# Feed-forward product read from PSUM until the mix, an fp32 second product, and a new order table, in a state-space, mixture-of-experts and feed-forward decoder layer

## The chip, the cores and the metric

The kernel runs on one core of a Trainium2 chip. The time is device time in microseconds of one execution; the median of three runs stands for a kernel. Engines are TensorE (PE; PEld is its weight load), VectorE (DVE), ScalarE (ACT), GpSimd (POOL) and SyncE (SP), which issues the DMAs.

## The reference, cut to what matters

The input x has 32 x 64 tokens of width 128, so 2048 tokens. Three residual blocks follow each other, each with a layer norm:

```python
x = layernorm(x + gelu(s4d_conv(x)))                       # state-space convolution along the 64 positions
h = relu(einsum('edi,bsi->bsed', proj_in, x))              # 8 experts, hidden width 256
o = einsum('eid,bsed->bsei', proj_out, h)
x = layernorm(x + einsum('bsei,bse->bsi', o, gate))        # gate: sum of ctx where the token id is e
hidden = x @ W1 + b1                                       # 128 -> 512
imag = w_imag * sin(theta + hidden * 0.1)
q = hidden + (cos(theta) * w_real + sin(theta) * w_imag) * imag * 0.1
x = layernorm(x + relu(q) @ W2 + b2)                       # 512 -> 128
```

## The kernel before, in words

The 2048 tokens are four groups g of GT = 512 tokens. A group goes through: the convolution (stage names mul_*, inverse, gelu, z1, stats1 to norm1), a turn to feature-major layout split in a high and a low fp32r part (xt_turn, xt_high, xt_low), then 16 mixture blocks n (8 experts, two halves of 128 hidden features), then the second norm and turn (o_evac, o_turn, z2, stats2, var2, rstd2, norm2, x2_turn, x2_high, x2_low), then four feed-forward blocks m of 128 hidden features, then y_evac, out_turn, z3, stats3 to norm3 and the store. There are 64 mixture blocks n and 16 feed-forward blocks m in all; m = 4g to 4g+3 belong to group g.

Products that need fp32 accuracy are made of three fp32r matmuls (`three`, lines 1006, 1007 and 1011: high x high, low weight x high, high weight x low). A mixture block is `first_product` (PE, three matmuls into one of HR = 3 banks), `gate_block` (DVE, relu times gate, line 844), `high` (ACT, line 560), `low` (POOL, line 435) and, LAG = 4 slots later, `second_product` (PE, three matmuls).

A feed-forward block is, in this order:

1. `f_first` (PE, three matmuls into bank 1 or 2). It waits until `f_hid` of block m - 2 has emptied the bank.
2. `f_turn` (ACT): phase in whole turns out of PSUM to SBUF, line 568. For the nine blocks not in ROUND_DVE also line 577, the rounding by adding 12582912; for the other seven the rounding is on DVE, line 853.
3. `f_hid` (ACT, line 582): the product plus b1 to SBUF; frees the bank.
4. `f_frac` (DVE, line 854): rounded minus turns, both in SBUF.
5. `f_sine` (ACT, line 587).
6. `f_mix` (DVE, line 861): sine times a constant plus hid, both in SBUF.
7. `f_high` (ACT, line 594, or POOL, line 459, for m = 11 to 13): relu rounded to fp32r.
8. `f_low` (DVE, line 871): the low part of the relu.
9. `f_second` (PE, three matmuls).

Each engine runs its own instructions in order. The order is one table of slots by hand: in slot t every engine issues its part of mixture block t and of each stage whose slot is t (SLOTS, plus LATE for single groups; F_STEP is the distance of feed-forward blocks). So a stage's slot sets what it stands behind on its engine; semaphores carry the data waits. The turns of all groups share one PSUM bank, `t_ps` (`before_read` makes a turn wait until the one before it is read). `keep_clock` (line 946) issues matmuls of no use: REST_SLOT and REST_LOW put 28 of them into the last slots. After slot 63 no mixture block is left; what follows is called the tail here.

Other stages named by the prediction, with lines: convolution multiply 758 and inverse 985 (PE); masks 738 (DVE); `gate_spread`, an fp32 matmul of 64 x 128 by 64 x 512, line 966 (PE); `xt_low` 794; `z2` 890; norm2 on DVE 782; norm3 on ACT 542; `o_evac` 601; `x2_high` 619; `x2_low` 904; `y_evac` 632; all turns 1015 (PE); rstd 425 (POOL).

Of the kernel before, what the change touches and what calls it, by code (L numbers as in the profile page):

```python
# [33 lines left out]
SLOTS = {  # L34

    "mul_ue": -13, "mul_uo": -11, "mul_ve": -9, "mul_vo": -8, "inverse": -7, "gelu": -7,
    "z1": -6, "stats1": -6, "var1": -5, "rstd1": -5, "norm1a": -4, "norm1b": -3,
    "xt_turn": -2, "xt_high": -2, "xt_low": -1,

    "o_evac": 19, "o_turn": 20, "z2": 21, "stats2": 21, "var2": 21, "rstd2": 21, "norm2": 23, "x2_turn": 25,  # L40
    "x2_high": 23, "x2_low": 26,

    "f_first": 27, "f_turn": 29, "f_hid": 30, "f_frac": 30, "f_sine": 31, "f_mix": 33, "f_high": 34,
    "f_low": 35, "f_second": 37,

    "y_evac": 51, "out_turn": 54, "z3": 53, "stats3": 56, "var3": 57, "rstd3": 59, "norm3": 60,
}
# [1149 lines left out]
```

## Time and profile before

| | |
|---|---|
| median of 3 runs | 213.53 us (212.05 to 214.72) |
| profiled execution | 213.42 us, span 211.5 us |
| PE busy | 174.8 us, 83% |
| DVE busy | 176.2 us, 83% |
| POOL busy | 144.9 us, 69% |
| ACT busy | 125.6 us, 59% |
| mean granted TensorE clock | 0.961 |

The span is the time from the first to the last instruction of the profiled execution; about 1.9 us lie around it. Busy shares are averages over the head (to about 37 us), the mixture phase (37 to 173 us) and the tail (173 to 211.5 us). Matmul ends are modelled: matmuls that follow each other without a gap start 0.23 us apart at the full clock though each is shown with 0.39 us, so it is the start times that tell how full PE is.

### The profile page before, as it was taken

What the parts mean: (1) busy time and instruction counts of PE and PEld (TensorE: products, weight loads), DVE (VectorE), ACT (ScalarE), POOL (GpSimd) and SP (SyncE); (2) the same over time, 40 slices, a digit from 0 to 9 for tenths busy, and PEclk for the clock granted to TensorE, in tenths of its full rate; (3) what the DMA queues carried; (4) which work ended last, traced back from release to release, by engine and by line L of the source; (5) the groups of instructions that cost most, each with busy time, mean ns of one, the idle gap of its engine ahead of it and who ended that gap; (6) DMA issues with size and microseconds to landing.
All of it is one profiled execution on the core that took longest, in us unless ns stands there. A gap on an engine that the chain in (4) does not pass through costs nothing.

```text
span 211.5 us, 2573 instructions
## 1 busy us (share of the span) xinstructions
PE 174.8 (83%) x716; PEld 116.4 (55%) x716; DVE 176.2 (83%) x379; ACT 125.6 (59%) x225; POOL 144.9 (69%) x141
## 2 busy tenths in 40 slices
PE   0786998899999894976999969999975998789650
PEld 0333535356374563652887858888854765456330
DVE  7899777498699899794568999998999787978991
ACT  5579322454426543234599479789546878649733
POOL 7799546987547999764869986989755981162422
PEclk9999559999999999999999999999999699999997
DMA  4990000028045005999800000000000010001002
GB/s 99 405 398 5 2 0 2 0 81 122 0 80 122 6 1 105 134 178 198 152 33 0 0 0 3 2 2 0 0 0 5 0 50 0 0 2 50 2 0 99
DMA packets 5502, 12.34 MB, mean 58 GB/s; under 512 B 472, under 2 KB 600, under 8 KB 5232
## 3 DMA queue, kind: packets, MB, share of 16 engines
q1 hardware_dynamic: 5488, 12.18, 23.8%
q8 instruction: 5, 0.08, 0.1%
q14 instruction: 9, 0.07, 0.1%
HBM read 11.09 MB, written 1.10 MB: 58 GB/s over the span
## 4 chain that ended last, share of the span: by engine, by line
DVE 21%; PE 20%; POOL 10%; issue 10%; ACT 3%; POOLq 0%; ACTq 0%; DVEq 0%
POOL hb_l L435 7%; PE bank L1011 6%; PE bank L1006 6%; PE bank L1007 5%; DVE scr L844 4%; DVE stat L763 3%; POOL rs L425 3%; DVE tbuf L854 2%; DVE tbuf L758 1%; DVE tbuf L861 1%; DVE act_l L871 1%; DVE scr L915 1%; DVE uv L758 1%; DVE scr L782 1%; DVE ppow L782 1%
## 5 line engine op out<-in xcount | busy, mean ns | idle before, releaser
L435 POOL TENSOR_TENSOR hb_l<-scr,hb_h 128x512 fp32r<-128x512 f32 x64 | 92.6, 1460 | 24.3 <-ACT hb_h L560 24.1
L560 ACT ACTIVATE hb_h<-scr 128x512 fp32r<-128x512 f32 x64 | 39.9, 629 | 41.5 <-DVE scr L844 41.3
L844 DVE SCALAR_TENSOR_TENSOR scr<-bank,gbuf 128x512 f32<-128x512 f32 x64 | 43.5, 684 | 18.5 <-PE bank L1011 15.8
L425 POOL TENSOR_TENSOR rs<-ve,nhalf 128x4 f32<-128x4 f32 x11 | 13.2, 1200 | 23.4 <-DVE ve L777 23.4
L1006 PE MATMUL bank<-xt_h,win_h 128*128 128x512 f32 x64 | 27.1, 423 | 0.5 <-ACT xt_h L553 0.5
L1011 PE MATMUL bank<-xt_l,win_h 128*128 128x512 f32 x64 | 25.7, 401 | 0.8 <-DVE xt_l L794 0.8
L1006 PE MATMUL bank<-hb_h,wout_h 128*128 128x512 f32 x64 | 25.6, 400 | 0.1
L1007 PE MATMUL bank<-xt_h,win_l 128*128 128x512 f32 x64 | 25.3, 396 | 0.0
L1011 PE MATMUL bank<-hb_l,wout_h 128*128 128x512 f32 x64 | 25.3, 395 | 0.0
L1007 PE MATMUL bank<-hb_h,wout_l 128*128 128x512 f32 x64 | 25.2, 394 | 0.0
L1006 PEld LDWEIGHTS bank<-xt_h,win_h 128*128 128x128 f32 x64 | 12.1, 190 | 11.1 <-issue 4.1
L854 DVE SCALAR_TENSOR_TENSOR tbuf<-scr,tbuf 128x512 f32<-128x512 f32 x16 | 15.6, 976 | 2.0 <-ACT scr L577 1.6
L738 DVE SCALAR_TENSOR_TENSOR gbuf<-gbuf 128x512 f32<-128x512 int32 x16 | 15.5, 974 | 0.3 <-issue 0.3
L861 DVE SCALAR_TENSOR_TENSOR tbuf<-tbuf,cff 128x512 f32<-128x512 f32 x16 | 14.6, 915 | 0.2 <-ACT tbuf L587 0.2
L871 DVE SCALAR_TENSOR_TENSOR act_l<-tbuf,act_h 128x512 fp32r<-128x512 f32 x16 | 13.4, 836 | 1.5 <-POOL act_h L459 1.4
L1011 PEld LDWEIGHTS bank<-xt_l,win_h 128*128 128x128 f32 x64 | 12.2, 190 | 4.0 <-DVE xt_l L794 1.2
L1006 PEld LDWEIGHTS bank<-hb_h,wout_h 128*128 128x128 f32 x64 | 12.3, 192 | 3.6 <-ACT scr L601 1.0
L946 PE MATMUL bank<-win_h 128*128 128x512 f32 x46 | 12.7, 414 | 1.6 <-ACT uv L493 1.6
L1007 PEld LDWEIGHTS bank<-hb_h,wout_l 128*128 128x128 f32 x64 | 12.3, 192 | 2.7
L1011 PEld LDWEIGHTS bank<-hb_l,wout_h 128*128 128x128 f32 x64 | 12.2, 190 | 2.7
L1007 PEld LDWEIGHTS bank<-xt_h,win_l 128*128 128x128 f32 x64 | 12.2, 191 | 1.9
L935 PE MATMUL bank<-xs,scr 64*128 64x512 f32 x32 | 10.7, 752 | 1.2 <-ACT tbuf L493 1.2
(188 smaller groups left out, 346.8 us busy)
## 6 DMA issues: line engine op xcount, KB each, us to landing
gbuf<-gates SPq DMA_DIRECT2D x6, 1024.0 KB, 12.4
xs<-in_x_dram SPq DMA_DIRECT2D x2, 512.0 KB, 5.0
gbuf<-in_w_in_dram SPq DMA_DIRECT2D x1, 1024.0 KB, 7.4
gbuf<-in_w_out_dram SPq DMA_DIRECT2D x1, 1024.0 KB, 10.5
out_dram<-scr SPq DMA_DIRECT2D x4, 256.0 KB, 2.5
gbuf<-in_gate_id_dram SPq DMA_DIRECT2D x1, 512.0 KB, 8.0
gbuf<-in_gate_w_dram SPq DMA_DIRECT2D x1, 512.0 KB, 8.8
scr<-in_w_dram SPq DMA_DIRECT2D x2, 256.0 KB, 10.7
```

The source lines that it names most:

```text
L425: tt(rs[o][:, :], ve[o][:, :], nhalf[:, :], ALU.pow).then_inc(s_power[k], 1)
L435: tt(hb_l[:, n % RING, :], gated[n % RING], hb_h[:, n % RING, :].bitcast(F32), ALU.subtract) \
L560: av(hb_h[:, n % RING, :], gated[n % RING], ACT.Copy).then_inc(S["hi"], 1)
L738: stt(mask[n % MR], ids[:, GT * a:GT * (a + 1)], float(e), gws[:, GT * a:GT * (a + 1)], ALU.is_equal, ALU.mult).then_inc(S["mask"], 1)
L844: stt(gated[n % RING], h_ps[n % HR], 0.0, gate_g[g % NGB][:, e * GT:(e + 1) * GT], ALU.max, ALU.mult).then_inc(S["gated"], 1)
L854: stt(turn[m % FB], whole[m % 2], ROUND, turn[m % FB], ALU.subtract, ALU.subtract) \
L861: stt(hid[f], turn[f], cff[:, f:f + 1], hid[f], ALU.mult, ALU.add).then_inc(S["mix"], 1)
L871: stt(act_l[:, m % AR, :], hid[m % FB], 0.0, act_h[:, m % AR, :].bitcast(F32), ALU.max, ALU.subtract).then_inc(S["al"], 1)
L946: mm(dst, win_h[:, 0:P], win_h[:, 0:GT], start=True, stop=True)
L1006: mm(dst, wh, vh, start=first, stop=False)
L1007: mm(dst, wl, vh, start=False, stop=False)
L1011: return mm(dst, wh, vl, start=False, stop=last)
```

## The change

- `hid`, `f_hid`, `f_turn` and the DVE rounding go. `f_whole` (ACT) writes the phase in turns, out of PSUM, to an int32 tile. `f_frac` (DVE) takes product times constant (PSUM) minus that integer (SBUF). `f_sine` gets its angle offset as a bias. `f_mix` reads the product again from PSUM. b1 is added in the relu (`f_relu`, ACT, all 16 blocks).
- `f_low`, the fp32r split of the relu and of W2 go. `f_second` is one fp32 matmul instead of three fp32r ones.
- The bank of a feed-forward product is held until `f_mix`: `f_first` of m waits for the mix of the block that had the bank last. F_BANK gives banks 1, 2, 1, 2, ..., and 1, 2, 4, 1 to the last group.
- In the last group the turns go to bank 6 and y to bank 0.
- The order table is written anew, in quarters of a slot (Q = 4): AT gives for each stage its place u for every group or block. Of the keep_clock matmuls from slot 70 on, 3 are left (REST).
- PARTS and MOE can cut a group into parts, but here each holds the four whole groups.

```diff
-SLOTS = {
-    ...
-    "o_evac": 19, "o_turn": 20, "z2": 21, "stats2": 21, "var2": 21, "rstd2": 21, "norm2": 23, "x2_turn": 25,
-    "x2_high": 23, "x2_low": 26,
-    "f_first": 27, "f_turn": 29, "f_hid": 30, "f_frac": 30, "f_sine": 31, "f_mix": 33, "f_high": 34,
-    "f_low": 35, "f_second": 37,
-    "y_evac": 51, "out_turn": 54, "z3": 53, "stats3": 56, "var3": 57, "rstd3": 59, "norm3": 60,
-}
-F_STEP = (4, 4, 2, 1)
-LATE = {
-    1: {"y_evac": 65, "out_turn": 67, "z3": 66, "stats3": 67, "var3": 71, "rstd3": 70, "norm3": 71},
-    2: {"mul_ue": 17, "mul_uo": 18, "mul_ve": 19, "mul_vo": 20, "inverse": 21, ...
-        "y_evac": 79, "out_turn": 82, "z3": 85, "stats3": 89, "var3": 90, "rstd3": 92, "norm3": 91},
-    3: {"mul_ue": 21, "mul_uo": 22, "mul_ve": 23, "mul_vo": 24, "inverse": 26, ...
-        "o_turn": 68, "z2": 68, "stats2": 68, "var2": 69, "rstd2": 69, "norm2": 70, "x2_turn": 73,
-        "x2_high": 71, "x2_low": 72, "f_first": 74, "f_turn": 76, "f_hid": 77, "f_frac": 77, "f_sine": 78,
-        "f_mix": 79, "f_high": 83, "f_low": 81, "f_second": 83, "y_evac": 91, "out_turn": 88, "z3": 91, ...
-}
+Q = 4
+AT = {
+    "mul_ue": (13, 68, 86),
+    "mul_uo": (21, 76, 78),
+    "mul_ve": (29, 75, 95),
+    "mul_vo": (33, 80, 86),
+    "inverse": (37, 89, 104),
+    ...
+    "xt_turn": (57, 114, 177),
+    "xt_high": (57, 114, 177),
+    "xt_low": (59, 123, 176),
+    "o_evac": (74, 135, 199, 265),
+    "o_turn": (83, 151, 210, 268),
+    "z2": (84, 148, 204, 283),
+    "stats2": (84, 151, 206, 283),
+    "var2": (85, 152, 213, 285),
+    "norm2": (93, 157, 216, 290),
+    "x2_turn": (102, 169, 229, 287),
+    "x2_high": (93, 161, 223, 282),
+    "x2_low": (99, 168, 232, 293),
+    "f_first": (109, 127, 141, 163, 178, 191, 205, 221, 237, 240, 255, 264, 292, 294, 298, 301),
+    "f_whole": (110, 122, 142, 157, 174, 189, 206, 222, 236, 238, 250, 264, 291, 295, 299, 304),
+    "f_frac": (115, 131, 144, 159, 179, 195, 214, 224, 243, 252, 261, 270, 293, 299, 300, 305),
+    "f_sine": (115, 134, 146, 165, 181, 197, 212, 226, 245, 248, 260, 273, 294, 298, 302, 306),
+    "f_mix": (126, 135, 154, 170, 188, 202, 216, 233, 247, 260, 263, 285, 296, 300, 304, 308),
+    "f_relu": (124, 140, 150, 172, 188, 204, 219, 235, 247, 260, 269, 278, 297, 301, 305, 309),
+    "f_second": (134, 150, 166, 182, 198, 215, 232, 246, 268, 271, 277, 289, 299, 303, 307, 313),
+    "y_evac": (177, 246, 290, 321),
+    "out_turn": (188, 254, 295, 316),
+    "z3": (187, 252, 293, 314),
+    "stats3": (191, 263, 302, 318),
+    "var3": (199, 268, 308, 323),
+    "rstd3": (195, 270, 312, 318),
+    "norm3": (212, 279, 311, 341),
+    ...
-        REST_SLOT = {70: 3, 72: 5, 78: 10, 87: 4}
-        REST_LOW = {9: 4, 12: 2}
+        REST = {281: 3}
+        F_BANK = (1, 2) * (FW // 2 - 2) + (1, 2, 4, 1)
...
-                if t == 15:
-                    weight_low(3, w2_l, w2_raw, w2_h, range(1))
...
+            def f_whole(m):
+                f = m % FB
+                act.wait_ge(S["fin"], m + 1)
...
+                if m >= 2:
+                    act.wait_ge(S["frac"], piece_free(2, m) + 1)
+                av(piece(whole, m), f_ps(m), ACT.Identity, bias=tbias[:, f:f + 1], scale=0.1 * INV_TWO_PI) \
+                    .then_inc(S["whole"], 1)
...
-                stt(turn[m % FB], whole[m % 2], ROUND, turn[m % FB], ALU.subtract, ALU.subtract) \
+                stt(f_cols(turn, m), f_ps(m), 0.1 * INV_TWO_PI, piece(whole, m), ALU.mult, ALU.subtract) \
                     .then_inc(S["frac"], 1)
...
-                stt(hid[f], turn[f], cff[:, f:f + 1], hid[f], ALU.mult, ALU.add).then_inc(S["mix"], 1)
+                stt(f_cols(turn, m), f_cols(turn, m), cff[:, f:f + 1], f_ps(m), ALU.mult, ALU.add) \
+                    .then_inc(S["mix"], 1)
...
+                if F_BANK[m] in F_BANK[:m]:
+                    pe.wait_ge(S["mix"], max(k for k in range(m) if F_BANK[k] == F_BANK[m]) + 1)
...
-                three(y_ps, w2_h[:, w], w2_l[:, w], act_h[:, r, :], act_l[:, r, :], f == 0, f == FB - 1,
-                      (S["al"], m + 1), REST_LOW.get(m, 0)) \
-                    .then_inc(S["fout"], 1)
+                mm(y_cut(p), w2_sb[:, w], piece(act_f, m), start=f == 0, stop=f == FB - 1).then_inc(S["fout"], 1)
```

Four places u make one old slot; u = 4t is the place of mixture block t.

## Rows read from the trace of the kernel before

**Rows 1.** The page, part 1: busy us, share of the span, instructions.

```profile
PE 174.8 (83%) x716; PEld 116.4 (55%) x716; DVE 176.2 (83%) x379; ACT 125.6 (59%) x225; POOL 144.9 (69%) x141
```

**Rows 2.** Windows: length, then busy (count) of PE, PEld, DVE, ACT, POOL, granted clock, DMA share.

```profile
37.00:90.00 53.00, 48.35 (x201) 28.20 (x201) 43.53 (x77) 23.02 (x40) 42.38 (x31) 1.00 0.36 65
90.00:173.00 83.00, 74.15 (x328) 57.85 (x327) 71.56 (x136) 58.24 (x104) 63.51 (x49) 0.98 0.20 39
173.00:211.50 38.50, 25.74 (x105) 16.74 (x105) 29.95 (x80) 24.10 (x45) 12.21 (x12) 0.96 0.06 21
```

**Rows 3.** Windows of 15 us in the mixture phase, same columns.

```profile
135.00:150.00 15.00, 15.00 (x69) 12.41 (x68) 13.92 (x21) 12.94 (x23) 13.38 (x9) 1.00 0.00 1
150.00:165.00 15.00, 11.47 (x52) 8.86 (x51) 14.93 (x33) 8.00 (x15) 9.44 (x7) 0.98 0.01 2
```

**Rows 4.** Waits of PE from 37 to 173 us: us in total, times, longest.

```profile
PE bank L1015 <- DVE scr L782: 3.0, 2, 1.8
PE bank L985 <- DVE scr L890: 2.6, 1, 2.6
PE bank L1011 <- DVE x_l L904: 2.2, 1, 2.2
PE bank L985 <- DVE x_l L904: 1.9, 1, 1.9
PE bank L1015 <- DVE ppow L782: 1.3, 1, 1.3
PE bank L1011 <- DVE xt_l L794: 0.8, 1, 0.8
```

**Rows 5.** Timeline of PE: start, us, line, operands; at both levels of the clock.

```profile
45.33 1.12 PE L966 MATMUL bank<-gbuf,scr 64*128 64x512 f32 x2
46.39 0.50 PE L1006 MATMUL bank<-xt_h,win_h 128*128 128x512 f32 x1
...
165.01 0.63 PE L1006 MATMUL bank<-hb_h,wout_h 128*128 128x512 f32 x1
165.43 0.63 PE L1007 MATMUL bank<-hb_h,wout_l 128*128 128x512 f32 x1
```

**Rows 6.** Groups of instructions of DVE: count, busy us, mean ns, idle before and releaser.

```profile
L844 DVE SCALAR_TENSOR_TENSOR scr<-bank,gbuf 128x512 f32<-128x512 f32 x64 | 43.5, 684 | 18.5 <-PE bank L1011 15.8 <-issue 1.9 <-ACT hb_h L560 0.7
L854 DVE SCALAR_TENSOR_TENSOR tbuf<-scr,tbuf 128x512 f32<-128x512 f32 x16 | 15.6, 976 | 2.0 <-ACT scr L577 1.6
L861 DVE SCALAR_TENSOR_TENSOR tbuf<-tbuf,cff 128x512 f32<-128x512 f32 x16 | 14.6, 915 | 0.2 <-ACT tbuf L587 0.2
L871 DVE SCALAR_TENSOR_TENSOR act_l<-tbuf,act_h 128x512 fp32r<-128x512 f32 x16 | 13.4, 836 | 1.5 <-POOL act_h L459 1.4
```

**Rows 7.** Timeline of DVE: a norm, the mix of m = 7, z2 of group 3, one fraction.

```profile
122.75 3.44 DVE L782 TENSOR_SCALAR scr<-scr,mv,rs 128x128 f32<-128x128 f32 x4
...
168.41 1.71 DVE L861 SCALAR_TENSOR_TENSOR tbuf<-tbuf,cff 128x512 f32<-128x512 f32 x1
...
181.64 0.69 DVE L890 TENSOR_TENSOR scr<-bank,xs 128x512 f32<-128x512 f32 x1
...
191.99 0.69 DVE L854 SCALAR_TENSOR_TENSOR tbuf<-scr,tbuf 128x512 f32<-128x512 f32 x1
```

**Rows 8.** Timeline of ACT: `f_turn` of m = 7, and the tail.

```profile
159.98 0.67 ACT L568 ACTIVATE tbuf<-bank,tbias 128x512 f32<-128x512 f32 x1
...
192.72 0.63 ACT L587 ACTIVATE tbuf<-tbuf 128x512 f32<-128x512 f32 x1
...
202.51 0.69 ACT L632 ACTIVATE scr<-bank,fc 128x512 f32<-128x512 f32 x1 [1.32 <-PE bank L1011]
```

**Rows 9.** Timeline of PE, tail.

```profile
173.12 0.50 PE L1006 MATMUL bank<-x_h,w_h 128*128 128x512 f32 x1 [0.50 <-ACT tbuf L582]
...
178.01 0.39 PE L1011 MATMUL bank<-hb_l,wout_h 128*128 128x512 f32 x1
...
179.77 0.63 PE L1015 MATMUL bank<-ident,scr 128*128 128x128 f32 x4 [0.93 <-ACT scr L601]
...
189.41 0.50 PE L1011 MATMUL bank<-x_l,w_h 128*128 128x512 f32 x1 [0.28 <-DVE x_l L904]
```

More of the change, by code:

```diff
@@ L212, in s4d_moe_ffn_decoder @@
             "oev ot z2 stats2 var2 rstd2 xn2 x2t x2h x2l "
-            "fin turn whole fev frac sine mix ah ahp al fout "
+            "fin whole frac sine mix relu fout "
             "yev yt z3 stats3 var3 rstd3 res resd")
@@ L259, in s4d_moe_ffn_decoder, with own, tiles_in, due @@
-        LAST_SLOT = slot("norm3", G - 1)
-        TB = 11
-        TE = 14
-        ROUND_DVE = (8, 9, 10, 12, 13, 14, 15)
+        def own(k, p):
+            return k + (PARTS[p][0] % 2 if k == 2 else 0)
+        def tiles_in(k, p):
+            return range(TG) if k == 0 else tiles_of(p)
+        FIRST = {stage: G - len(at) for stage, at in AT.items() if len(at) < G and stage not in ("consts", "w1_low")}
+        FIRST.update({"mask": MR, "spread": 3, "spread_copy": 3})
+        def due(stage, u):
+            return [i + FIRST.get(stage, 0) for i, at in enumerate(AT[stage]) if at == u]
@@ new lines, in f_relu @@
+                av(piece(act_f, m), f_cols(turn, m), ACT.Relu, bias=fc[:, 3 * FB + f:3 * FB + f + 1]) \
+                    .then_inc(S["relu"], 1)
+            for u in range(LAST + 1):
+                t = u // Q if u % Q == 0 else None
+                for p in due("o_evac", u):
+                    act.wait_ge(S["out"], NB * (min(p, len(MOE) - 1) + 1))
+                    if p >= 1:
+                        act.wait_ge(S["ot"], PARTS[p][0])
+                    av(cut(o_sb, p), o_part(p), ACT.Copy).then_inc(S["oev"], 1)
+                if t is not None and t < NM:
+                    high(t)
+                for e in due("spread_copy", u):
+                    gate_copy(e)
+                for i in due("rows", u):
+                    gate_rows(i // 2, i % 2)
+                for g in due("gelu", u):
@@ L633, in _ @@
[L633 to L635 removed]
+                for p in due("x2_high", u):
+                    act.wait_ge(S["x2t"], p + 1)
+                    if p >= 1:
+                        act.wait_ge(S["fin"], FB * PARTS[p][0])
+                    av(cut(x2_h, p), cut(turn_ps(p), p), ACT.Copy).then_inc(S["x2h"], 1)
+                for m in due("f_relu", u):
+                    f_relu(m)
```

443 lines of the change are left out of this document (209 added, 234 removed).

## The prediction

> **What bounds the kernel now.** I read the page's engine shares first. TensorE and VectorE are both 83% busy [rows 1], so the average names no bound. The windows by phase say more: in the mixture phase, 37 to 173 us, PE is busy 48.4 of 53 and 74.2 of 83 us, DVE 43.5 and 71.6, ACT 23.0 and 58.2, POOL 42.4 and 63.5 [rows 2]. Every mixture block has six matmuls that start 0.23 us apart at full clock, so a block costs PE 1.4 us whatever the others do. From 135 to 150 us PE has no idle time at all; from 150 to 165 us it is busy 11.5 of 15 and DVE 14.9 [rows 3]. So PE is the bound wherever it isn't stopped, and DVE is the engine that stops it. The waits of PE say where: for the norm before the second turn (3.0 us in two waits, 1.3 in a third), for the low part of x2 (2.2, and 1.9 before an inverse that shares the turn bank), for z2 (2.6), for the low part of xt (0.8) [rows 4]; one more, 0.5, is for `f_hid` to empty a bank [rows 9]. That is 12.3 us. After the 2.2 us stop the matmuls start 0.43 us apart (165.01, 165.43) [rows 5]: TensorE's clock was granted at 1.2 GHz. The mean of 0.98 over 83 us [rows 2] makes 83 x 0.02 / 0.5 = 3.3 us at the lower level, half of it lost, 1.7 us. In the tail, 38.5 us, no engine is full [rows 2]: there the chain of group 3 counts, each step waiting for the one before.
>
> **The change: the second product.** Three fp32r matmuls, 3 x 0.23 = 0.69 us, become one fp32 matmul. The trace has this form in the gate spread (line 966): two records from 45.33, and the next matmul starts at 46.39, so 1.06 us [rows 5]. It has 64 rows of weights where the new one has 128, but the same 128 columns and 512 moved columns; I take 1.06, with 0.8 to 1.3 as bounds. The Trainium skill ("FP8 and Floating Point Precision", TensorE Precision Notes) gives true fp32 four passes through the array; four starts 0.23 apart would be 0.92 us, and the sum below would be 1 us smaller. The measured row is taken. It runs against the change: PE, the bound of the phase, gets more work. In the new order eight second products (m 0 to 7, u up to 246) stand before the end of mixture block 63; in the old one seven did (block 7 stood at slot 65). So the phase takes 8 x 1.06 - 7 x 0.69 = **+3.6 us** (1.6 to 5.6) on PE, nothing hiding it.
>
> **What DVE loses.** `f_low` (16 x 836 ns, 13.4 us) goes. `f_frac` and `f_mix` have today both tensors in SBUF and take 976 and 915 ns on average, while `gate_block`, which reads PSUM and SBUF, takes 684 [rows 6]. The new forms read one of the two from PSUM, so I take 0.69 each: 16 x (0.29 + 0.23) = 8.3 us less. Without the seven roundings that is 21.7 of 176 us. The Trainium skill ("SBUF — State Buffer", Who interferes with whom) says that a DVE instruction with two SBUF inputs contends with GpSimd for a shared port pair, and one with at most one SBUF input doesn't. The long means of rows 6 agree. The norm of 3.44 us for four small instructions [rows 7] is such a case as well, and the change leaves its form as it is. ACT loses 16 `f_hid`, nine roundings and W2's split and gains three relus. POOL loses three relus and W2's low part. None of this is time by itself. It pays only through the waits of PE.
>
> **The waits in the mixture phase, one by one, with the new order.** The norm waits: norm2 of group 0 no longer stands behind a convolution multiply (u 92 then, 95 now), and x2_turn of group 1 moves from 164 to 169 behind one more mixture block (1.4) and a second product (1.06), more than its 1.8; norm2 of group 2 is four places earlier (216 for 220). I take 2.8 of 3.0 and 1.3 of 1.3. x2_low of group 2 stands where it stood, but DVE had 14.9 of 15 us there and has a third of its feed-forward instructions gone and the others shorter: 2.0 of 2.2, and with it the 1.7 of the low clock. x2_low of group 0 goes before two gate blocks (99 for 104): 1.4 of 1.9. The inverse of group 2 moves back by one block: 1.3 of 2.6. xt_low goes before gate block 15: 0.4 of 0.8. The bank wait: 0.5. Sum 11.4. PE's pace then runs into POOL's `low` and the ring of five, and into waits that the new order brings (below), so I leave 3.4 of it and take **-8.0 us** (-11.4 to -3). Net of the fp32 product the phase is 4.4 us shorter.
>
> **The tail.** To the end of block 63's second product (178.01 [rows 9]) three matmuls of a feed-forward second product go ahead of it today (0.7) and the bank wait (0.5) [rows 9]; both go: -1.2. From there to the third pass of block m = 12 (189.41 [rows 9]) o_evac, turn, z2, statistics, norm, turn, high and low part follow each other. The turn waited 0.93 for an evacuation that ACT began late [rows 9], and z2 began at 181.64 [rows 7], 1.2 us after the turn's end, for DVE had feed-forward work in front of it. In the new order o_evac (265) has nothing due behind it that it must follow except one `f_whole`, and z2 (283) stands ahead of the mix of m = 11 (285): -2.3. Then the last group: from 189.91 to y_evac at 202.51 [rows 8] are 12.6 us. New, from traced hand-overs of 0.72 us (fraction at 191.99, sine at 192.72 [rows 7, 8]): whole and fraction 1.45; then a period on ACT of sine (0.52), next whole to its fraction (0.72) and fraction to next sine (0.73), 1.97, three times, 5.9; sine, mix, relu of the last block 2.2; the fp32 product 1.15; 10.7, and y_evac behind norm3 of group 2 (311 before 321, four instructions) 0.7 more: 11.4, -1.2. The 9.0 us from y_evac to the end stay. That is -4.7 us; 25 of the 28 keep_clock matmuls are gone and the group's product has only three banks, so I take **-3.5 us** (-6 to +2).
>
> **New waits.** The product's bank is held until `f_mix`. Queued behind a waiting `f_first` on PE are mixture products, and DVE's gates wait for those. For m up to 8, 27 to 37 places lie between a block and the next in its bank, some seven blocks, which take 2.1 us each (136 us / 64), 14 us; from 7 to 9 it is 19 and from 8 to 10 it is 18 (237 to 255), 9.5 us. The turn instruction of m = 7 started at 159.98 [rows 8] and its mix ended at 170.12 [rows 7], 10.1 us. I take nothing for the first, and 0.6 or so for the others, within the 3.4. The turn o_turn of groups 1 and 2 (151, 210) now stands on PE behind the place where DVE wants it (148, 204): DVE idles up to 3.4 us (four matmul triples and a turn) with a gate block queued behind, but PE has three product banks to go on with. Nothing, if DVE has the slack computed above; 2 us if not. The head to 37 us is left as it is.
>
> **Sum.** 213.4 (profiled: span 211.5 and 1.9 around it, equal to the median 213.5) + 3.6 - 8.0 - 3.5 = **205.5 us**, 3.8% less.
>
> **Rivals.** *Half the gain* (0.24). The waits are the ends of chains (norm, turn, high, low) whose length the port sets (3.44 [rows 7]), and the freed DVE time falls where PE ran at its own pace, as from 135 to 150 us. Then PE gets back 4 us, pays 3.6, and the tail gives 3: 210 us. For it: 15 whole us without idle time; against it: four of the waits are moved apart in the order itself.
>
> *The clock falls in the tail* (0.12). Without the keeping matmuls PE stops for an us or two between x2_turn and the last products. At 1.2 GHz a fp32 product takes 2.1, a triple 1.3 (0.43 each [rows 5]); on the chain lie x2_turn, one triple, the last product, the last turn, +2.6, and PE's period of triple and product, 3.4, takes the place of ACT's 1.97 three times, +4.3: 212.4 us. Against it: the new PE work between x2_turn and y_evac is 8 of 12 us, and an early stop of 2.6 us did not lower the clock [rows 2, 4]. The Trainium skill ("TensorE: Matmul & The Clock Gate", A second HAM failure mode) says that micro-idles between groups of matmuls make the clock oscillate; by that rule the 212.4 would come out.
>
> *Slower: DVE stays the late engine in group 2* (0.11). Its place is u 216 to 264. If DVE remains full there, whole to mix takes 10.1 us as for m = 7, and 18 places are 4.5 blocks, 7.5 us at 1.66 a block (between PE's own 1.4 and today's 2.1, for I count on shorter stops): PE waits 2.6 us for a bank at each of m = 9, 10 and 11, +7.8, with one stretch at the lower clock, +1.7, and the waits of this stretch (1.3, 2.2, 1.7, 0.5) aren't recovered, +5.7: 205.5 + 15.2 = 220.7 us. It decides from the point where whole to mix is longer than 4.5 blocks. For it: rows 3; against it: three of DVE's four feed-forward instructions there become shorter or go.
>
> *The change doesn't make the form it names*: were the fp32 product 0.7 us and the low clock absent, 201; I count it in the forecast's range.
>
> **How the numbers follow.** Forecast 0.53, its own range 200.5 to 209.5. A measurement of this kernel can tell about 2% from no change, so the border is 209.3. Faster by over 2%: forecast 0.51, half gain 0.09, clock 0.02: 0.62. Slower by over 2% (217.8): 0.10. Within: 0.28. The range takes in half gain and clock, and leaves out the slow rival and the bounds' far end: 199.5 to 213.5.
>
> **What would show it.** Two records per second product with the next matmul 1.06 us after the first; line of `f_frac` and `f_mix` at 0.69 us with no long ones; the PE waits of rows 4 sum to 4 us or less; the last matmul of block 63's second product near 172.4 instead of 178.0 (-4.4 - 1.2), and 31.2 instead of 33.5 us from there to the end; clock at full to the last turn. The prediction is wrong if PE waits for `f_mix` before `f_first`, if PE stands at turns of groups 1 and 2 as before, or if fp32 products take 2 us in the tail.

## The result, and the profile after

The changed kernel takes **199.84 us** (median, 199.35 to 200.1) against 213.42 for the kernel before in the same rounds: a ratio of 0.936, with 0.930 to 0.942 as the 95% interval, so 6.4% less. The prediction was 205.5 us with 199.5 to 213.5 around it. The sign and the mechanism held; the size fell short by 5.7 us. The range held by 0.3 us only, and the result lies 0.7 us outside the range that the prediction gave for its forecast alone (200.5 to 209.5).

The page of the changed kernel, its engine shares and its costliest groups:

```profile
span 198.0 us, 2433 instructions
...
PE 170.0 (86%) x675; PEld 109.1 (55%) x675; DVE 154.8 (78%) x357; ACT 114.1 (58%) x202; POOL 130.9 (66%) x137
...
L898 DVE SCALAR_TENSOR_TENSOR tbuf<-tbuf,consts,bank 128x512 f32<-128x512 f32 x16 | 11.9, 743 | 4.7 <-ACT tbuf L618 4.7
L891 DVE SCALAR_TENSOR_TENSOR tbuf<-bank,scr 128x512 f32<-128x512 f32 x16 | 11.0, 686 | 2.8 <-ACT scr L611 2.8
```

Against [rows 1] DVE has lost 21.4 us of work and PE 4.8; PE is now the fullest. The fraction (line 891) takes 686 ns where it took 976, the mix (line 898) 743 where it took 915 [rows 6]. The chain that ended last was made of 21% DVE and 20% PE before, and is made of 57% PE now.

Three cuts of the span serve for all kernels below: the start of the first and of the last of the 64 `gate_block` instructions on DVE, and the end. What lies between the first two is called the **phase** here, what follows the last one the **tail**. The line's instructions, grouped (ns min/median/max, first and last start), before and after:

```profile
L844 DVE SCALAR_TENSOR_TENSOR scr<-bank,gbuf x64: 674/684/693, 37.5 to 172.3; 128x512 f32<-128x512 f32 x64
```

```profile
L883 DVE SCALAR_TENSOR_TENSOR scr<-bank,gbuf x64: 672/681/693, 37.9 to 163.8; 128x512 f32<-128x512 f32 x64
```

The phase went from 134.8 to 125.9 us (-8.9), the tail from 39.2 to 34.2 (-5.0), the head from 37.5 to 37.9 (+0.4): -13.5, the whole difference of the spans.

**The phase.** The windows of the changed kernel (the columns of [rows 2]), the last one a stretch of the tail:

```profile
37.00:90.00 53.00, 50.68 (x210) 29.69 (x209) 45.84 (x86) 23.53 (x41) 41.46 (x30) 1.00 0.34 64
90.00:163.00 73.00, 71.30 (x310) 53.97 (x310) 57.05 (x120) 49.69 (x89) 55.12 (x47) 1.00 0.22 46
163.00:198.00 35.00, 21.50 (x76) 11.92 (x74) 21.14 (x66) 21.14 (x37) 7.52 (x10) 0.87 0.06 23
182.00:187.00 5.00, 4.64 (x8) 1.46 (x6) 4.59 (x15) 3.70 (x7) 1.01 (x1) 0.66 0.01 2
```

From 90 to 163 us PE is busy 71.3 of 73, with the clock at its full level. DVE has 16 us to spare there, where it had 11.4 of 83 [rows 2]. The waits of PE in the phase, all that the trace puts above 0.1 us:

```profile
PE bank L1014 <- DVE scr L919: 1.5, 1, 1.5
PE bank L1035 <- DVE scr L883: 0.8, 2, 0.5
PE bank L995 <- DVE gbuf L772: 0.7, 1, 0.7
PE bank L1035 <- ACT xt_h L593: 0.5, 1, 0.5
PE bank L1043 <- DVE scr L818: 0.3, 1, 0.3
PE bank L1014 <- DVE x_l L933: 0.2, 1, 0.2
PE bank L1043 <- DVE ppow L818: 0.2, 1, 0.2
```

Without the mask (line 995) that is 3.5 us; PE's waits without the masks were 11.8 before [rows 4]. The norm waits of 3.0 and 1.3 are 0.3 and 0.2, though the norm itself is no faster. The second norms of groups 0 and 1 on DVE's timeline, four small instructions each:

```profile
89.07 1.11 DVE L818 TENSOR_SCALAR scr<-scr,mv,rs 128x128 f32<-128x128 f32 x4
...
118.32 4.00 DVE L818 TENSOR_SCALAR scr<-scr,mv,rs 128x128 f32<-128x128 f32 x4
```

Group 1's took 3.44 in [rows 7] and takes 4.00 here; it now stands where PE doesn't wait for it.

**The second product.** PE's timeline at the second product of one feed-forward block:

```profile
154.31 1.02 PE L1128 MATMUL bank<-acts,w_sb 128*128 128x512 f32 x2
154.76 0.79 PE L1035 MATMUL bank<-xt_h,win_h 128*128 128x512 f32 x1
155.40 0.39 PE L1036 MATMUL bank<-xt_h,win_l 128*128 128x512 f32 x1
```

The next matmul is shown from 154.76, inside the product, and the one after it from 155.40. At a spacing of 0.23 the first of them occupies PE from 155.17, so the fp32 product takes 155.17 - 154.31 = **0.86 us**. E7 below, which issues the product twice, has two of them directly behind each other, 0.85 us apart.

**The tail.** PE's timeline again; the first line is the end of the last mixture block's second product, 176.96 the third pass of the product of m = 12, and the rest the stop ahead of its fp32 product and the matmuls behind it:

```profile
168.61 0.39 PE L1039 MATMUL bank<-hb_l,wout_h 128*128 128x512 f32 x1
...
176.96 0.50 PE L1039 MATMUL bank<-x_l,w_h 128*128 128x512 f32 x1
...
181.25 1.13 PE L1128 MATMUL bank<-acts,w_sb 128*128 128x512 f32 x2 [1.97 <-ACT acts L627]
...
182.60 0.63 PE L1036 MATMUL bank<-x_h,w_l 128*128 128x512 f32 x1
183.03 0.63 PE L1039 MATMUL bank<-x_l,w_h 128*128 128x512 f32 x1
```

The 178.01 of [rows 9] is 168.61 now, and 189.41 is 176.96: from one to the other 8.35 us for 11.4. After a stop of 1.97 us the matmuls start 0.43 us apart (182.60, 183.03), and the mean granted clock of 182 to 187 us is 0.66: 5 x 0.34 / 0.5 = 3.4 us at 1.2 GHz. ACT in the same stretch:

```profile
177.50 0.69 ACT L611 ACTIVATE scr<-bank,consts 128x512 int32<-128x512 f32 x1 [0.36 <-PE bank L1039]
...
181.11 0.70 ACT L618 ACTIVATE tbuf<-tbuf,consts 128x512 f32<-128x512 f32 x1
181.72 0.67 ACT L611 ACTIVATE scr<-bank,consts 128x512 int32<-128x512 f32 x1
182.63 0.72 ACT L627 ACTIVATE acts<-tbuf,fc 128x512 f32<-128x512 f32 x1 [0.24 <-DVE tbuf L898]
183.25 0.71 ACT L618 ACTIVATE tbuf<-tbuf,consts 128x512 f32<-128x512 f32 x1
...
189.09 0.67 ACT L665 ACTIVATE scr<-bank,fc 128x512 f32<-128x512 f32 x1
```

The sines (line 618) start 2.14 us apart; whole, relu and sine fill that time but for 0.24 us. So ACT with its exchange with DVE sets the pace of the last group, as the prediction had it (1.97, the relu not counted), and not PE. From first whole to y_evac it is 177.50 to 189.09, 11.6 us.

### The profile page after: what moved, and what is told of

It is laid out like the page before. It is cut to its first block, busy times and chain, and to the rows that moved or that the text cites. A ratio compares the mean times of both kernels' runs of the same rounds, so it can differ in the third digit from the quotient of the medians.

```text
span 198.0 us, 2433 instructions
## 1 busy us (share of the span) xinstructions
PE 170.0 (86%) x675; PEld 109.1 (55%) x675; DVE 154.8 (78%) x357; ACT 114.1 (58%) x202; POOL 130.9 (66%) x137
## 4 chain that ended last, share of the span: by engine, by line
PE 57%; DVE 18%; ACT 11%; issue 8%; POOL 4%; ACTq 0%; POOLq 0%; DVEq 0%
PE bank L1035 12%; PE bank L1039 11%; PE bank L1036 11%; PE bank L995 5%; PE bank L1014 4%; PE bank L1128 3%; DVE scr L883 3%; PE bank L964 3%; PE bank L975 3%; POOL hb_l L483 2%; PE bank L1043 2%; ACT tbuf L534 2%; DVE uv L792 2%; POOL rs L472 2%; DVE tbuf L792 2%
## 5 line engine op out<-in xcount | busy, mean ns | idle before, releaser
L483 POOL TENSOR_TENSOR hb_l<-scr,hb_h 128x512 fp32r<-128x512 f32 x64 | 86.7, 1375 | 23.4 <-ACT hb_h L601 23.1
L883 DVE SCALAR_TENSOR_TENSOR scr<-bank,gbuf 128x512 f32<-128x512 f32 x64 | 43.0, 683 | 9.8 <-PE bank L1039 7.9
L1035 PE MATMUL bank<-xt_h,win_h 128*128 128x512 f32 x64 | 29.9, 467 | 1.4 <-DVE scr L883 0.8
L472 POOL TENSOR_TENSOR rs<-ve,nhalf 128x4 f32<-128x4 f32 x11 | 11.4, 1041 | 29.1 <-DVE ve L812 27.9
L1035 PE MATMUL bank<-hb_h,wout_h 128*128 128x512 f32 x64 | 25.1, 393 | 0.0
L1128 PE MATMUL bank<-acts,w_sb 128*128 128x512 f32 x32 | 17.4, 635 | 3.0 <-ACT acts L627 3.0
L627 ACT ACTIVATE acts<-tbuf,fc 128x512 f32<-128x512 f32 x16 | 11.5, 719 | 10.5 <-DVE tbuf L898 10.4
L898 DVE SCALAR_TENSOR_TENSOR tbuf<-tbuf,consts,bank 128x512 f32<-128x512 f32 x16 | 11.9, 743 | 4.7 <-ACT tbuf L618 4.7
L891 DVE SCALAR_TENSOR_TENSOR tbuf<-bank,scr 128x512 f32<-128x512 f32 x16 | 11.0, 686 | 2.8 <-ACT scr L611 2.8
L618 ACT ACTIVATE tbuf<-tbuf,consts 128x512 f32<-128x512 f32 x16 | 11.4, 714 | 2.4 <-DVE tbuf L891 2.4
## 6 DMA issues: line engine op xcount, KB each, us to landing
scr<-in_w_dram SPq DMA_DIRECT2D x1, 256.0 KB, 11.8
```

What stands on the lines that cost most here:

```text
L472: tt(rs[o][:, c], ve[o][:, c], nhalf[:, c], ALU.pow).then_inc(s_power[k], 1)
L483: tt(hb_l[:, n % RING, w], gated[n % RING][:, w], hb_h[:, n % RING, w].bitcast(F32), ALU.subtract) \
L618: av(f_cols(turn, m), f_cols(turn, m), ACT.Sin, bias=sbias[:, f:f + 1], scale=TWO_PI_SAFE) \
L627: av(piece(act_f, m), f_cols(turn, m), ACT.Relu, bias=fc[:, 3 * FB + f:3 * FB + f + 1]) \
L883: stt(gated[n % RING][:, w], h_ps[n % HR][:, w], 0.0, gate_g[g % NGB][:, e * GT + a * P:e * GT + b * P], ALU.max, ALU.mult).then_inc(S["ga ...
L898: stt(f_cols(turn, m), f_cols(turn, m), cff[:, f:f + 1], f_ps(m), ALU.mult, ALU.add) \
```

## The experiments

All twelve kernels ran beside the kernel before. Phase and tail are cut as above, from each kernel's profiled execution; they are the better measure of a cause, because the head takes 35.6 to 37.9 us for reasons that no edit touches. Between kernels whose heads differ, a phase can be compared to about 1 us (last section).

| kernel | us | ratio (95%) | span | phase | tail |
|---|---|---|---|---|---|
| before | 213.4 | | 211.5 | 134.8 | 39.2 |
| after | 199.84 | 0.936 (0.930 to 0.942) | 198.0 | 125.9 | 34.2 |
| E1 new forms, old order | 212.5 | 0.995 (0.991 to 0.999) | 211.0 | 131.0 | 44.4 |
| E2 before, fp32 second product | 211.6 | 0.994 (0.990 to 0.998) | 209.4 | 132.7 | 39.4 |
| E3 after, three passes, all blocks | 215.0 | 1.009 (1.005 to 1.014) | 214.3 | 136.1 | 40.6 |
| E3b three passes, m 0 to 7 | 208.9 | 0.982 (0.975 to 0.988) | 207.0 | 136.6 | 34.6 |
| E4 after, clock kept in the tail | 199.6 | 0.935 (0.930 to 0.941) | 197.7 | 126.2 | 34.2 |
| E5 after, product copied out | 203.9 | 0.956 (0.951 to 0.961) | 201.4 | 128.4 | 37.2 |
| E7 after, product issued twice | 204.6 | 0.960 (0.955 to 0.966) | 202.2 | 131.9 | 34.4 |
| E9 after, old order until 236 | 205.7 | 0.966 (0.959 to 0.972) | 202.8 | 132.8 | 34.2 |
| E10 new order, old-like forms | 221.3 | 1.039 (1.033 to 1.046) | 218.9 | 140.8 | 42.5 |
| E11 E3b, products one block later | 204.6 | 0.960 (0.954 to 0.966) | 202.4 | 130.4 | 36.2 |
| E12 before, places moved | 216.3 | 1.014 (1.007 to 1.022) | 214.4 | 138.1 | 39.2 |
| E13 after, inverse moved | 201.6 | 0.945 (0.939 to 0.950) | 200.5 | 128.5 | 34.4 |

**E1: the new forms in the old order.** AT holds the old places times four, 22 of the keep_clock matmuls are in; forms and F_BANK are the new ones.

```diff
-    "mul_ue": (13, 68, 86),
-    "mul_uo": (21, 76, 78),
+    "mul_ue": (12, 68, 84),
+    "mul_uo": (20, 72, 88),
     ...
-        REST = {281: 3}
+        REST = {280: 3, 288: 5, 312: 10, 348: 4}
```

> The new forms (PSUM reads, int32 turns, fp32 second product, b1 in the relu) in the old order: every stage at its old slot, only f_first of m = 11 moved behind out_turn of group 1 so that the longer hold of its bank can't lock up, and 22 of the 28 keeping matmuls. Theory (PE is the bound, its stops at the turns were both late DVE work and bad places in the order, each about half of the gain): DVE relief alone closes the waits for the low part of x2 (2.2 plus 1.7 of low clock) and a part of the norm waits, and the tail loses f_low and f_hid: 206 us. Rival 'the forms do it all': 200 to 202 us, as the changed kernel. Rival 'the order does it all': 212 to 214 us, as before.

The phase is 3.8 us shorter than before and the tail 5.2 longer. Together that is 1.4 us more; the time is 0.5% less only with the head of the profiled execution, 1.9 us shorter, so the 0.5% can't be put down to the forms. In the phase the stop of 2.2 us for the low part of x2 is gone with its low clock, and of the 4.3 us for norms 2.6 are left; those for z2 (2.7), for the low part of x2 of group 0 (1.9) and for the low part of xt (0.8) stand as in [rows 4]. The waits of PE from 166 us to the end, and its timeline at the longest of the three stops on the mix:

```profile
PE bank L1035 <- DVE tbuf L898: 6.7, 3, 3.3
```

```profile
170.56 0.80 PE L1035 MATMUL bank<-x_h,w_h 128*128 128x512 f32 x1 [3.33 <-DVE tbuf L898]
171.15 0.63 PE L1036 MATMUL bank<-x_h,w_l 128*128 128x512 f32 x1
171.58 0.63 PE L1039 MATMUL bank<-x_l,w_h 128*128 128x512 f32 x1
```

`f_first` waits 6.7 us in three goes for the mix of the block that had its bank, because the bank is now held that long; after the longest stop the matmuls start 0.43 us apart. This is the mechanism of the slower rival, with its low clock, in the tail. The new forms don't pay by themselves in the order that was made for the old ones.

**E2: the fp32 product alone, on the kernel before.**

```diff
-        act_h, act_l = sb("act_h", [P, AR, GT], F32R), sb("act_l", [P, AR, GT], F32R)
+        acts = sb("acts", [P, AR, GT])
     ...
-            def f_low(m):
     ...
```

(`f_low` and W2's split go, and `f_second` is one fp32 matmul.)

> The kernel before with one part of the change: the second product is one fp32 matmul, W2 isn't split, f_low is gone; f_hid, f_turn, roundings, order as before, keeping matmuls before the relu's wait. Theory: PE pays 7 x (0.86 - 0.69) = 1.2 us in the mixture phase, by the 0.86 us that the product took in the trace of the changed kernel, DVE loses 13.4 us of work, which shortens some of PE's stops, and four steps of 0.7 us go from the tail where DVE was queued: 209 to 211 us. Rival 'fp32 costs more than it frees': 214 to 216 us. Rival 'f_low was DVE's trouble, and all of it': 204 us or less.

The phase is 2.1 us shorter, the tail the same, and the time 0.6% less (0.2 to 1.0). The prediction's two terms pull against each other here: seven products at 0.17 us more each on PE, and 13.4 us less on DVE. DVE's relief wins, though little.

**E3 and E3b: three passes in the changed kernel.** E3 brings `f_low` and the three fp32r matmuls back for all blocks, with b1 left out; E3b for m = 0 to 7 alone, the ones in the phase, with b1 left out in those.

```diff
+    "f_low": (131, 147, 163, 179, 195, 212, 229, 243, 266, 269, 276, 288, 298, 302, 306, 310),
     ...
-                mm(y_cut(p), w2_sb[:, w], piece(act_f, m), start=f == 0, stop=f == FB - 1).then_inc(S["fout"], 1)
+                three(y_cut(p), w2_h[:, w], w2_l[:, w], act_h[:, m % AR, :], act_l[:, m % 2, :], f == 0, f == FB - 1,
+                      (S["al"], m + 1)).then_inc(S["fout"], 1)
```

> The changed kernel with one part undone: all second products are three fp32r matmuls again, with a split relu (f_low on DVE, placed between relu and product), W2 split in the head and on GpSimd; b1 is left out of the relu and its low part. New order and PSUM forms stay. Theory (PE paces the mixture phase at 0.86 a fp32 product against 0.69): the phase is 8 x 0.17 = 1.4 us shorter, the tail 0.7 to 1 us longer by f_low on the last chain: 199 to 199.5 us. Rival 'f_low on DVE is what stopped PE before': the phase gets 2 us or more longer, 202 to 204 us.

> As the run with three passes, but only for m 0 to 7 (groups 0 and 1, inside the mixture phase); groups 2 and 3 keep the fp32 product. b1 is left out of m 0 to 7. Theory: phase 1.4 us shorter, tail as in the changed kernel: 198.4 us. Rival 'DVE has no room for f_low': 201 us or more. Rival 'a third engine or the ring of gated tiles takes over when PE is lighter': 199.8 us, no change.

Both missed by far: 215.0 for 199 to 199.5, 208.9 for 198.4. The rivals that DVE has no room for `f_low` had the sign right, and in E3 were too small as well (202 to 204). E3's tail is 6.4 us longer, where 1 at most was expected. PE's longest waits in the phase of E3b:

```profile
PE bank L1059 <- DVE act_l L916: 8.9, 5, 3.1
```

The 1.4 us of PE work that the three passes save (8 x 0.17) are nothing beside 8.9 us of waiting for the low part, which I had put three places ahead of its product. So the fp32 form's worth in this order isn't its time on PE; it takes away an instruction that would stand, on DVE, between the relu and the product.

**E11: was it only the place?** E3b with the eight second products one block later, `f_low` eight places ahead of each, and what follows the product (y_evac, turn, z3) later with it.

```diff
-    "f_second": (134, 150, 166, 182, 198, 215, 232, 246, 268, 271, 277, 289, 299, 303, 307, 313),
+    "f_second": (138, 154, 170, 186, 202, 219, 236, 250, 268, 271, 277, 289, 299, 303, 307, 313),
     ...
-    "f_low": (131, 147, 163, 179, 195, 212, 229, 243),
+    "f_low": (130, 146, 162, 178, 194, 211, 228, 242),
```

> As the run with three passes for m 0 to 7, with the place mended: there f_low stood three places before its product, and PE waited 8.9 us for it; here f_low is 8 places before, the products of m 0 to 7 one mixture block later, and y_evac, out_turn and z3 of groups 0 and 1 four places later. b1 is left out of m 0 to 7. Theory (it was the place, not the amount of work): no wait for the low part, phase 127 us less 1.4 for eight products of 0.69 instead of 0.86: 198.5 to 199.5 us. Rival 'DVE has no room for eight f_low, wherever they stand': 203 us or more.

204.6: the later products win back 4.3 of E3b's 9.1 us, and 4.8 remain against the changed kernel. The waits for the low part fall from 8.9 to 1.3; new ones stand at the turns, for the second norm (line 828), of groups 0 and 1:

```profile
PE bank L1063 <- DVE scr L828: 2.2, 2, 1.2
...
PE bank L1059 <- DVE act_l L916: 1.3, 2, 0.7
```

Group 1's (1.0), and 1.0 more for group 2's, fit the DVE time of the `f_low` ahead of them, which is argued. Group 0's (1.2, at 89.8 us; 0.3 in the changed kernel) stands before the first `f_low` and isn't its doing; E3 and E3b have it too.

So about half of E3b's loss was my placement, and the rest comes with the three-pass form at the places that it has in E11. Of the 4.8 us, 4.5 are in the phase and 2.0 in the tail, against 2.1 less in the head; what the tail's part comes from isn't shown.

**E10: the new order with forms like the old ones.** E3, and the product is copied to SBUF by ACT (E5's edit) too; whole turns stay integer, b1 is left out.

> The new order with nearly the old forms: product copied to SBUF by f_hid, mix from the copy, relu split in high and low, three-pass second product; of the new forms only f_whole (int32) and f_frac from PSUM stay, and b1 is left out of the relu. Theory now (the old order with the new forms gave only 0.5%, so the order carries most of the gain, the forms the room that it needs): mixture phase 127 to 129 us, tail 3 us longer: 202 to 204 us. Rival 'order and forms only work together': the phase is back at 133 or more, 208 us or more.

221.3 us, 3.9% more than before, which is what the rival here said (208 or more) and far from the 202 to 204 that I held likelier. The low part has 12.0 us of PE's waits, in six goes of up to 3.5. As its place is mine, and E11 shows that the place counts, 221.3 is no more than an upper bound on what such forms would take in an order fitted to them.

**E12: the kernel before with single places moved** as the prediction's wait list names them: in slots, x2_low of group 0 to 24, xt_low, o_evac and x2_turn of group 1 to 14, 34 and 42, of group 2 inverse to 22, xt_turn to 28, z2 and stats2 to 51 and norm2 to 54, of group 3 stats1 to 29, with some convolution multiplies.

```diff
+    0: {"x2_low": 24},
     1: {...,
+        "xt_low": 14, "o_evac": 34, "x2_turn": 42},
     2: {...,
+        "inverse": 22, "xt_turn": 28, "xt_low": 30, "o_evac": 50, "z2": 51, "stats2": 51, "norm2": 54},
```

> The kernel before (old forms) with only the places in the mixture phase moved as the new order moves them, in whole slots: x2_low of group 0 at 24, xt_low of group 1 at 14, x2_turn of group 1 at 42, inverse of group 2 at 22, norm2 of group 2 at 54, with the stages around them. Theory (half of PE's stops are places, half are late DVE work, which stays here): the waits of 0.8, 1.9 and half of 2.6 and 1.8 close, 4 of 12 us; 209.5 to 211 us. Rival 'without the room on DVE the moved places only move the stop': 212.5 us or more.

216.3 instead of 209.5 to 211. The rival (212.5 or more) held: the stops are moved, and not removed. PE's waits of E12 beside [rows 4]:

```profile
PE bank L979 <- DVE scr L884: 3.6, 1, 3.6
PE bank L1005 <- DVE act_l L865: 3.0, 2, 2.4
PE bank L1005 <- DVE x_l L898: 2.3, 1, 2.3
PE bank L1009 <- DVE x_l L898: 1.8, 1, 1.8
```

The norm waits are gone from the head of the list, the low parts of x2 still take 2.3 and 1.8, z2 before the inverse takes 3.6 for 2.6, and the low part of the relu, which is not in the list of [rows 4], takes 3.0. In the kernel before, with its fuller DVE, what these places won one step lost another; other places weren't tried.

**E5: the product copied out of PSUM.** The changed kernel with a copy of the product to SBUF by ACT, read there by the mix; the bank is free when the fraction and the copy are done.

```diff
+            def f_hid(m):
+                act.wait_ge(S["fin"], m + 1)
+                if m >= FB:
+                    act.wait_ge(S["mix"], m - FB + 1)
+                av(hid[m % FB], f_ps(m), ACT.Copy).then_inc(S["fev"], 1)
     ...
-                stt(f_cols(turn, m), f_cols(turn, m), cff[:, f:f + 1], f_ps(m), ALU.mult, ALU.add) \
+                stt(f_cols(turn, m), f_cols(turn, m), cff[:, f:f + 1], hid[f], ALU.mult, ALU.add) \
```

> The changed kernel with one part undone: ACT copies the feed-forward product to SBUF (f_hid, before f_whole), the mix reads the copy, and the bank is free after f_frac and the copy, not after f_mix. New order, fp32 product as changed. Theory (in the mixture phase PE sets the pace and ACT has room, 50 of 73 us busy; only the last group's chain feels the copy): the phase stays at 127 us, the tail grows by 0.57 for the first block and 0.57 for each of three periods of ACT, 2.3 us: 202 us. Rival 'the PSUM reads are what relieved DVE beside GpSimd, so the phase slows too': 205 us or more. Rival 'the longer hold of the bank had cost something': 200 us or less.

203.9 us, 4.1 more than without the copy (202 was expected, with the phase unchanged): 2.5 in the phase, 3.0 in the tail, 2.1 less in the head. Its mix and its copy, the first on DVE and the second on ACT:

```profile
L908 DVE SCALAR_TENSOR_TENSOR tbuf<-tbuf,consts 128x512 f32<-128x512 f32 x16 | 15.2, 951 | 4.9 <-ACT tbuf L626 4.8
```

```profile
L620 ACT ACTIVATE tbuf<-bank 128x512 f32<-128x512 f32 x16 | 9.3, 583 | 0.7 <-PE bank L1049 0.7
```

The mix takes 951 ns with both tensors in SBUF and 743 with one in PSUM, 3.3 us over the sixteen; and the copy lies in ACT's period, which sets the last group. Holding the bank costs nothing in the new order: PE's waits of the changed kernel have none for the mix, in the phase or in the tail.

**E7: the second product issued twice** for m = 0 to 7, so y is doubled in groups 0 and 1.

```diff
+                if m < 8:
+                    mm(y_cut(p), w2_sb[:, w], piece(act_f, m), start=f == 0, stop=False)
```

> The changed kernel with the fp32 second products of m 0 to 7 issued twice, so that y of groups 0 and 1 is doubled. Theory (PE has no idle time in the mixture phase, and a product costs 0.86 us there): 8 x 0.86 = 6.9 us longer, 206.7 us. Rival 'another engine paces the phase': 2 us or less longer, 200 to 202 us. By 1.06 us a product (the gate spread's row) it would be 8.5 longer, 208.3 us.

PE's timeline at one doubled product:

```profile
104.62 1.02 PE L1129 MATMUL bank<-acts,w_sb 128*128 128x512 f32 x2
105.47 1.02 PE L1130 MATMUL bank<-acts,w_sb 128*128 128x512 f32 x2
```

Eight more products are 8 x 0.86 = 6.9 us on PE; the phase is 6.0 us longer (the median 4.8, with a head 2.0 us shorter in the profiled execution). PE was hardly waiting in the changed kernel, so what is put on it shows almost whole. It fits 0.86 better than the 1.06 of the prediction, by which 8.5 us would have gone in.

The last group of E7 has the order of the changed kernel and another clock. The stop ahead of its first product, and the window that matches 182 to 187 us of the changed kernel:

```profile
185.22 1.12 PE L1130 MATMUL bank<-acts,w_sb 128*128 128x512 f32 x2 [1.95 <-ACT acts L627]
```

```profile
186.00:191.00 5.00, 3.29 (x8) 0.97 (x6) 4.56 (x15) 3.70 (x7) 1.01 (x1) 1.00 0.00 2
```

The clock stays at its full level, the four products still start 2.15 us apart (185.22, 187.37, 189.51, 191.66), and the tail is 34.4 us against 34.2.

**E4: the clock kept in the tail.** Fifteen keep_clock matmuls ahead of PE's waits for the relu of m = 12, 14 and 15.

```diff
+        KEEP = {12: 7, 14: 4, 15: 4}
     ...
+                keep_clock(h_ps[1], KEEP.get(m, 0))
```

> The changed kernel with 15 matmuls of no use before the last group's second products (7 at m = 12, 4 at 14, 4 at 15) which fill the stop of 2 us ahead of the 3.4 us at 1.2 GHz. Theory (PE isn't on the last group's chain, ACT's period of sine, whole, relu is): the clock stays at 2.4 GHz and the time is the same, 199 to 200.5 us. Rival 'the low clock costs its 1.7 us': 197.5 to 198.5 us.

Its window over the stretch that was at 0.66:

```profile
182.00:187.00 5.00, 4.57 (x16) 2.39 (x14) 4.28 (x15) 3.69 (x7) 1.21 (x2) 1.00 0.01 2
```

Full clock, and 199.6 us, the tail 34.2 in both. The 3.4 us at 1.2 GHz lie off the path. That the keeping matmuls cost what the clock gives back is ruled out by E7, whose tail ran at full clock without them and gained nothing either.

**E9: the old order until place 236,** the new one behind it, with the new forms.

> The changed kernel (all new forms) with the old order up to place 236 (feed-forward blocks 0 to 6 and all turns, norms and evacuations before it) and the new order from there, that is the end of group 2's feed-forward and the tail. Theory (with the new forms, the old order took 132.0 us from the first mixture product to gate block 63 against 127.0, and 44.4 against 34.1 us from there to the end): the tail's part of the order gives 10 us alone, the phase stays near 131: 203 to 204.5 us. Rival 'the tail was slow because the phase before it left work behind': tail 38 us or more, 207 us or more.

205.7 us (203 to 204.5 was expected). Against the changed kernel the phase is 6.9 us longer and the tail the same; against E1 the tail is 10.2 shorter and the phase 1.8 longer. So of the new order's worth with the new forms, 6.9 us lie in its first 236 places and 8.4 net in the rest, where E1 had 6.7 us of waits for the mix and a low clock behind them; by the medians it is 5.8 and 6.8 us. The longest waits of PE in its phase:

```profile
PE bank L1014 <- DVE scr L919: 2.6, 1, 2.6
PE bank L1043 <- DVE scr L818: 2.0, 2, 1.2
PE bank L1014 <- DVE x_l L933: 1.9, 1, 1.9
```

These are the stops for z2, norms and the low part of x2 of E1 again, where the changed kernel, with the same forms, has 1.5, 0.3 and 0.2. So the forms close the stop for the low part of x2 of group 2 in either order, and the places close these.

**E13: one of the waits that are left.** The inverse of group 2 (the 1.5 us wait for z2, line 919) from 89 to 93 with gelu, z1, the statistics and norm around it, and norm3 of group 2 from 311 to 322.

```diff
-    "inverse": (37, 89, 104),
+    "inverse": (37, 93, 104),
     ...
-    "norm3": (212, 279, 311, 341),
+    "norm3": (212, 279, 322, 341),
```

> The changed kernel, order touched in two places: the inverse of group 2 goes from 89 to 93 (gelu, z1, stats1, var1, rstd1 and half a norm after it), since PE still waits 1.5 us there for z2 of group 0; norm3 of group 2 goes behind y_evac of group 3 (322). Theory: 1.2 us less in the phase, 0.2 in the tail: 198.2 to 198.8 us. Rival 'the stop moves to the next turn, which shares the bank': 199.8 us.

201.6 us, 1.7 more, and more than the rival's 199.8 too. PE's waits between 80 and 100 us:

```profile
PE bank L1043 <- DVE scr L818: 2.0, 1, 2.0
PE bank L1014 <- DVE x_l L933: 1.2, 1, 1.2
```

The stop went to the next step of the chain. DVE's norm now begins beside a GpSimd instruction (DVE and POOL on the timeline):

```profile
87.53 3.07 DVE L818 TENSOR_SCALAR scr<-scr,mv,rs 128x128 f32<-128x128 f32 x4
...
87.76 2.51 POOL L483 TENSOR_TENSOR hb_l<-scr,hb_h 128x512 fp32r<-128x512 f32 x2 [1.07 <-ACT hb_h L601]
```

The same four took 1.11 us in the changed kernel, where they began at 89.07. No version beat the changed kernel by more than its uncertainty.

## Why the prediction came out as it did

- **The bound.** PE where nothing stops it, DVE as what stops it: E7 shows the first (6.0 of 6.9 us put on PE come out), and the lists of PE's waits the second. That the lighter DVE was needed for the new places is borne out by E10 and E12, each with places that I chose.
- **The fp32 product, +3.6.** Mis-sized. It takes 0.86, not 1.06: 8 x 0.86 - 7 x 0.69 = +2.1. The gate spread's 64-row form was a poor stand-in. The estimate from the four passes that the Trainium skill gives ("FP8 and Floating Point Precision", TensorE Precision Notes), 0.92 at a spacing of 0.23, was nearer.
- **DVE's loss, 21.7 us.** The 21.4 by the page comes near, but isn't the same sum. The 21.7 are `f_low` (13.4), the fraction and the mix, and these gave 13.4 + 4.6 + 2.7 = 20.7: the mix takes 743 ns and not 690, the fraction 686. The seven roundings are 3.3 more, and DVE's other instructions took 2.6 us longer than before, the second norm of group 2 alone 1.6 (2.44 before, 4.06 after). The prediction counted the norm among the instructions with two tensors in SBUF; it has one, and small operands of one value per partition. Beside a GpSimd instruction it still takes 3.07 us in E13 where it takes 1.11 without one. Sixteen mixes in PSUM against E5's in SBUF, 743 to 951, agree with the port rule of the Trainium skill ("SBUF — State Buffer", Who interferes with whom).
- **The waits, -8.0.** This is the term that was most off. The phase moved by -8.9, so without the product's +2.1 it was -11.0; I had listed 11.4 and held 3.4 back for POOL, the ring of five and new waits. Only 1.3 of that came, in small stops (lines 883 and 593). The traces account for 10.5 of the 11.0: 11.8 - 3.5 = 8.3 us of waits, 1.7 of low clock, 0.5 of masks (1.2 us before, which [rows 4] leaves out, and 0.7 after). Wait by wait the list was near: the inverse of group 2 was to keep 1.3 and kept 1.5, the one behind x2_low of group 0 was to keep 0.5 and kept 0.2, and of xt_low's 0.8, half of which was to stay, nothing did. The bank wait of 0.5 stood both here and in the tail, which was a slip.
- **The tail, -3.5.** Worked out as -4.7 and cut by 1.2; -5.0 measured. To the end of block 63's second product -0.9 (-1.2 said), from there to the third pass of m = 12 -3.0 (-2.3 said), from that matmul's end to y_evac 12.6 to 11.6 (177.46 to 189.09), -1.0 (-1.2 said; ACT's period was 2.14 and not 1.97), and 8.9 for the 9.0 behind it.
- **New waits.** The bank hold was rightly costed at nothing for the new order. What decides it is the order: in the old one it is 6.7 us in the tail and 0.8 in the phase (E1).
- **Half the gain (210).** Didn't come: PE's waits fell as listed. The stretch without idle time, 135 to 150 us, wasn't typical of the phase.
- **The clock in the tail (212.4).** The low clock came, 3.4 us at 1.2 GHz behind a 1.97 us stop. The Trainium skill ("TensorE: Matmul & The Clock Gate", A second HAM failure mode) has the clock oscillate where TensorE micro-idles between groups of matmuls; this trace agrees. E7 and E13 had the same stop (1.95 and 1.98 us) and kept the full clock behind it, so the stop alone doesn't decide it, and what does isn't shown. The price didn't come: E4 and E7 are without the low clock and gain nothing, for ACT and DVE set the pace there.
- **Slower (220.7).** Not in the changed kernel; the stop on the mix and the low clock are those of E1, in the tail.
- **What would show it.** PE's waits sum to 3.5 us (4 or less was said). The end of block 63's second product is at 168.61 (172.4), and 29.4 us lie from there to the end (31.2). The product's 1.06 us and the full clock to the last turn failed.

The difference of 5.7 us is then 1.5 (product) + 3.0 (waits) + 1.5 (tail) - 0.4 (head), 5.6. The one general fault is the same in the waits and in the tail: a sum made from listed waits was cut by a round amount for which no row spoke.

**What stays open.** The change is forms and order together. Forms alone give 0.5% at most (E1), order with forms like the old ones loses. How fast the old forms would be in an order fitted to them as closely isn't shown: E10's low parts stand where I put them, E11's too, and E12 moved some places only. Of the forms, the int32 turns, b1 in the relu, and the banks of the last group weren't taken back one by one.

## What to carry to other kernels

When an engine that stops the bound is made lighter, the gain may need an order that uses the slack; test the form and the order apart, for here the one alone gave 0.5% and both 6.4%. Beside its duration, count for each instruction removed the place that it had between two others: three passes with `f_low` save 1.4 us of PE, and bringing them back for eight blocks cost 9.1 us at one place and 4.8 at another. And a low clock cost nothing where another engine set the pace: look at who ends the waits of the chain before paying to keep it up.
